# The first chunk of a three-layer interaction network: order of its copies and of its second layer

### What does this kernel compute?

```python
e = jnp.stack([tbl_0[ids[:, 0]], ..., tbl_38[ids[:, 38]]], axis=1)   # 512 x 39 x 16
h = x = e
for i, (W, b) in enumerate(zip(Ws, bs)):                             # three layers of 128
    Wr = W.reshape(39, h.shape[1], 128)
    z = jnp.einsum('bfd,bgd->bfgd', x, h)
    cur = relu(jnp.einsum('bfgd,fgl->bld', z, Wr) + b[None, :, None])
    if i != 2:
        h, direct = cur[:, :64], cur[:, 64:]
    else:
        direct = cur
    outs.append(direct)
z = jnp.concatenate(outs, axis=1).sum(-1)                            # 512 x 256
h = relu(concatenate([z, dense_ctx], axis=1) @ W_top1 + b_top1)
h = relu(h @ W_top2 + b_top2)
y = h @ W_top3
```

### What does the change do?

For the first chunk only, the order of work changes on all engines. SyncE issues all five `xrep` groups of chunk 0 ahead of the store of chunk 1 and of chunk 1's `xa` and `xb`; before, it issued one group, the store, one group, chunk 1's `xa` and `xb`, then three groups. TensorE, ScalarE and VectorE do layer 2 of chunk 0 ahead of layer 0 of chunk 1. GpSimd gathers chunk 3 ahead of its first arithmetic; VectorE takes one product of chunk 1 from it.

```diff
             load_first_x0()
             load_xrep(0, 0, range(0, 1))
+            load_xrep(0, 0, range(1, NG1))
             store_x(0, 1)
-            load_xrep(0, 0, range(1, 2))
             stored_x(0, 1)
             load_x0(0, 1)
-            load_xrep(0, 0, range(2, NG1))
             store_x(1, 0)
...
+                    if first and q == 0:
+
+                        sp.wait_ge(pre_stored, 16)
+                        sp.sem_inc(copies_begun, 1)
+                        load_xrep(0, 1, range(NG1 - 1))
+                        stored_x(1, 0)
+                        load_x0(1, 0)
+                        store_x(1, 1)
+                        load_xrep(0, 1, range(NG1 - 1, NG1))
+                        continue
...
             pool.wait_ge(ids_in, 32)
-            for c in range(3):
+            for c in range(4):
                 begin_gather(c // 2, c % 2)
                 gather(c % 2, range(NG))
...
                     if start:
+                        rest_b(1, 0, 1)
+                        rest_b(2, 0, 1)
                         product(1, 0)
                         product(1, 1)
-                        rest_b(1, 0, 1)
+                        rest_b(2, 0, 3)
                         rest0(pool, 1, 0)
-                        product(1, 2)
-
-                        begin_gather(1, 1)
-                        gather(1, range(NG))
-                        rest_b(2, 0, 1)
+
                         product(2, 0)
                         product(2, 1)
-                        rest_b(2, 0, 3)
+                        rest_b(1, 1, 1)
                         rest0(pool, 2, 0)
                         product(2, 2)
                         rest0(pool, 2, 1)
-                        rest_b(1, 1, 1)
                         product(2, 3)
...
-                    else:
+
+                    dve.wait_ge(h2_ready, (c + 1) * 2)
+                    stage(2, c, q)
+                    if first and q == 0:
 
                         dve.wait_ge(lo0_made, 1)
                         rest0(dve, 1, 1)
-
-                        dve.wait_ge(hi0_made, 3)
+                        product0(dve, 2, z0[:, 0])
+
                         dve.wait_ge(lo0_made, 2)
                         product0(dve, 3, z0[:, 1])
                         rest0(dve, 1, 2)
                         rest0(dve, 1, 3)
-
-                    dve.wait_ge(h2_ready, (c + 1) * 2)
-                    stage(2, c, q)
...
-                    layer12(1, c, (w12_in, 64) if first and q == 0 else (direct01_ready, c * 2 + 1))
+                    if first and q == 0:
+
+                        layer12(1, 0, (w12_in, 64))
+                        layer12(2, 0, (direct01_ready, 1))
+                        layer0(1, (direct01_ready, 2))
+                        continue
+                    layer12(1, c, (direct2_ready, 1) if known(c, 1) else (direct01_ready, c * 2 + 1))
...
+                    if start:
+                        for g in range(NG1):
+                            split12(1, 0, g)
+                        layer1(0, 0)
+                        for g in range(NG1):
+                            split12(2, 0, g)
+                            if g >= 3:
+                                split0(1, g - 3)
+                        layer2(0, next(banks))
+                        split0(1, 2)
+                        split0(1, 3)
+                        layer0(1, 1)
+                        continue
...
```

More of the change, by code:

```diff
@@ L368, in pair @@
                         load_x0(i + 1, q)
-                    if first and q == 0:
-                        sp.wait_ge(pre_stored, 16)
-                        sp.sem_inc(copies_begun, 1)
                     load_xrep(i1, q1, early)
@@ L748, in pair @@
                     end = last and q == 1
-                    layer12(1, c, (w12_in, 64) if first and q == 0 else (direct01_ready, c * 2 + 1))
+                    if first and q == 0:
[4 more added lines that the diff above has]
+                    layer12(1, c, (direct2_ready, 1) if known(c, 1) else (direct01_ready, c * 2 + 1))
                     if not end:
-                        layer0(c + 1, (direct01_ready, 1) if first and q == 0 else (direct2_ready, c))
+                        layer0(c + 1, (direct01_ready, 3) if known(c, 1) else (direct2_ready, c))
                     else:
@@ L884, in pair @@
                     start = first and q == 0
+                    if start:
[11 more added lines that the diff above has]
+                        continue
                     for g in range(NG1):
                         split12(1, c, g)
-                        if start and g >= 2:
-                            split0(1, g - 2)
                         if known(c, 1):
-                            if g in (0, 2):
-                                split0(2, 2 + g // 2)
-                        elif g == 0 and not start and not (last and q == 1):
+                            if g < K0:
+                                split0(2, g)
+                        elif g == 0 and not (last and q == 1):
                             split0(c + 1, 3)
-                        if g == 2 and not start:
+                        if g == 2 and not known(c, 1):
                             layer2(c - 1, layer2_bank[0])
-                    if start:
-                        split0(1, 3)
                     layer1(c, q)
-                    if not last and not start:
+                    if not last:
                         split0(c + 2, 0)
@@ L906, in pair @@
                             layer0(c + 1, 1 - q)
-                        if g in (1, 4) and not last and not start:
+                        if g in (1, 4) and not last:
                             split0(c + 2, 1 + g // 4)
-                        if g >= 3 and start:
-                            split0(2, g - 3)
                     layer2_bank[0] = next(banks)
```

### What did one profiled run look like?

One profiled execution on the slowest core, in us unless ns is written; L12 is line 12 of the kernel. 1 busy time (PEld: TensorE's weight loads), 2 busy tenths in 40 slices (PEclk: granted clock), 3 DMA queues, 4 the chain that ended last, 5 costly groups with the idle time before them and its releaser, 6 DMA issues.

```text
span 654.7 us, 7691 instructions
## 1 busy us (share of the span) xinstructions
PE 614.7 (94%) x1949; PEld 365.3 (56%) x1949; DVE 545.0 (83%) x495; ACT 300.4 (46%) x347; POOL 485.2 (74%) x331
## 2 busy tenths in 40 slices
PE   0765999999999999999999999999999999999998
PEld 0223655456565656556665656565566656565553
DVE  0444986998989898998989898989989899989881
ACT  0322453635455454536355454645364554534333
POOL 6757798989988888979898888889788864802120
PEclk9986999999999999999999999999999999999999
DMA  7689598796969789696969698785959595947500
GB/s 226 157 215 261 153 253 247 184 243 157 259 138 256 193 201 244 160 249 140 257 140 258 153 234 210 203 245 147 257 137 256 143 252 153 218 104 186 135 1 0
DMA packets 101717, 124.75 MB, mean 191 GB/s; under 512 B 41531, under 2 KB 44475, under 8 KB 101446
## 3 DMA queue, kind: packets, MB, share of 16 engines
q1 hardware_dynamic: 96582, 123.29, 72.7%
q0 software_dynamic: 5120, 1.29, 1.6%
HBM read 121.55 MB, written 2.98 MB: 190 GB/s over the span
## 4 chain that ended last, share of the span: by engine, by line
PE 76%; POOL 14%; issue 4%; DMA 2%; SPq 2%; DVE 1%; ACT 1%; POOLq 0%; ACTq 0%
PE acc L712 35%; PE acc L688 29%; PE acc L670 10%; POOL emb L412 6%; POOL hl L257 3%; POOL z L249 3%; POOL hlb L430 2%; PE zs L784 1%; DMA xrep<-xT 1%; SPq L320 1%; DMA emb<-table,rows_sb 1%; SPq L342 1%; PE zs L732 1%; DVE zs L507 1%; DVE zf L507 1%
## 5 line engine op out<-in xcount | busy, mean ns | idle before, releaser
L688 PE MATMUL acc<-hl,w_sb 128*128 128x512 f32 (+1 forms) x640 | 244.1, 498 | 1.4 <-ACT hl L832 1.4
L507 DVE TENSOR_TENSOR zf<-xrep,h 128x1024 f32<-128x1024 f32 x160 | 193.8, 1211 | 48.0 <-ACT h L802 30.7
L832 ACT CAST hl<-zs 128x1024 fp32r<-128x1024 f32 x112 | 113.6, 1014 | 185.0 <-DVE zs L507 146.1
L412 POOL DMA_INDIRECT emb<-table,rows_sb x160 | 156.1, 976 | 55.4 <-issue 41.4
L688 PEld LDWEIGHTS acc<-hl,w_sb 128*128 128x128 f32 (+1 forms) x640 | 120.7, 190 | 106.1 <-issue 78.5
L712 PE MATMUL acc<-zf,w1f_sb 128*128 128x512 f32 x320 | 154.5, 606 | 13.1 <-DVE zf L507 13.1
L430 POOL TENSOR_TENSOR hlb<-zb,hlb 128x1024 fp32r<-128x1024 f32 x48 | 114.1, 2377 | 68.2 <-ACT hlb L825 67.9
L712 PE MATMUL acc<-zf,w2f_sb 128*128 128x512 f32 x320 | 150.8, 593 | 1.1 <-DVE zf L507 1.0
L535 DVE TENSOR_TENSOR hl<-zs,hl 128x1024 fp32r<-128x1024 f32 x112 | 136.3, 1217 | 17.6 <-ACT hl L832 17.5
L507 DVE TENSOR_TENSOR zs<-xrep,h 128x1024 f32<-128x1024 f32 x112 | 136.8, 1222 | 0.0
L257 POOL TENSOR_TENSOR hl<-z,hl 117x1024 fp32r<-117x1024 f32 (+1 forms) x57 | 120.8, 2121 | 6.6 <-ACT hl L814 6.6
(11 more groups left out here) (41 smaller groups left out, 148.7 us busy)
## 6 DMA issues: line engine op xcount, KB each, us to landing
xrep<-xT SPq DMA_DIRECT2D x304, 256.0 KB, 5.3
xb<-xT SPq DMA_DIRECT2D x112, 234.0 KB
xrep<-xT SPq DMA_DIRECT2D x32, 128.0 KB
xa<-xT SPq DMA_DIRECT2D x16, 234.0 KB
emb<-table,rows_sb POOLq DMA_INDIRECT x160
xT<-emb SPq DMA_DIRECT2D x16, 72.0 KB, 2.3
pre_dram<-xrep SPq DMA_DIRECT2D x1, 1024.0 KB, 7.7
xrep<-pre_dram SPq DMA_DIRECT2D x1, 1024.0 KB, 9.3
```

The source lines that it names most:

```text
L412: pool.indirect_dma_start(out=emb[0:n, q, g, :], out_offset=None, in_=table, in_offset=bass.IndirectOffsetOnAxis(ap=rows_sb[0:n, q, g:g + ...
L507: dve.tensor_tensor(dst, in0, h_of[layer][:].unsqueeze(1).to_broadcast([P, H, CN]), ALU.mult).then_inc(made, 1)
L688: mm = pe.matmul(bank[:], w[0:rows, part_w, g, u, :], parts[0:rows, part_z, u, :], start=False, stop=(stop and u == H - 1))
L832: act.copy(hl[:, made[0] % HL_RING, 0], zs[:, made[0] % 2]).then_inc(hi_made, 1)
```

### How long did it take before?

| | us |
|---|---|
| median of 3 runs (lowest to highest) | 657.67 (656.75 to 658.01) |
| the profiled execution | 656.5 |
| its span | 654.7 |
| TensorE (PE) busy | 614.7 (94%) |
| VectorE (DVE) busy | 545.0 (83%) |
| GpSimd (POOL) busy | 485.2 (74%) |
| ScalarE (ACT) busy | 300.4 (46%) |

### What did the forecast say?

TensorE was taken as the bound, busy nearly always past the first chunks, so its idling at the start counts. The 9 us gain is more than taken back: 10 to near 20 us lost in sum, 12 taken; 670 us, 659 to 679.

### What happened to the run time?

Run time went up by 3.8%.

The changed kernel takes 682.69 us (681.69 to 683.72), the kernel before 657.84 us beside it: a ratio of 1.0381, interval 1.0361 to 1.0402, or 25 us slower. The profiled span is 681.3 us against 654.7.

What follows compares the result with a forecast made beforehand.

Steps and rivals of the forecast that it cites:

- The arrival of the copies: Chunk 0's start: last operand group estimated at about 54 us instead of 63.72, a gain of some 9 us.
- The store's place in the queue: Chunk 1's store behind the copies: issued at 41 us, landing at 44 us if it passes them, near 55 if not.
- the worse case: Store doesn't pass the queued copies, landing near 55 us; chunk 1's layer 1 starts at 104 us; near 20 us lost.
- GpSimd's order: Chunk 3's gather, needing the store, precedes chunk 0's first layer-1 low half (61 to 71 us); layer 1 ends 65 to 76.
- The waits between the layers: Chunk 0: layer 0 of chunk 1 no longer fills the wait between layers 1 and 2; two new waits, 3 us or more.
- The loss within chunk 1: Chunk 2's operands load late; chunk 4's gather at 116 us or later, against 104.26, holds up chunk 1's layer-2 low halves.
- the better: Store passes the queued copies, landing at 44 us; chunk 1's layer 1 starts at 92 us; 10 us lost in sum.

### Why the prediction had the direction right and the size wrong

The prediction said 670 us, 659 to 679; the kernel took 682.69 us. The main cause, outright: doing layer 2 of the first chunk ahead of the next layer 0 costs 18.8 us by itself (677.14 us against 658.38 with the layer order, and what goes with it on the other engines, alone changed; copies and store as before, the gather behind the first low half; the halves are the rounded high and low parts into which a product is split). With that order the earlier copies of chunk 0's replicated rows give back 9.9 us (667.24 us), and the gather of chunk 3, placed ahead of the first low half and waiting for the store that those copies push back, takes 15.5 us (682.69 us). These three make up the whole loss because each is counted from the one before, and the sizes hold for this order of counting only: in the old order of layers the same copies, moved alone, cost 11.4 us (669.79 us).

- **The arrival of the copies was right, what they bring only in part.** The last group of chunk 0's replicated rows was put at 54 us, and their gain at 9 us; the trace has 54.37 instead of 63.72 us. With the new order of layers and the gather out of the way the copies brought 9.9 us, but with the old order they cost 11.4 us, since chunk 1's operands came behind them.
- **The store's place in the queue was left open, and that was the first step to fail.** The prediction put the landing of chunk 1's store at 44 us if it passes the queued copies and near 55 us if not, and took a sum nearer to the first (12 us, of a range of 10 to 20). It landed at 55.6 us. The Trainium skill, "DMA: Bandwidth & Descriptors" (Queues, rings and completion order), says that on each DMA engine descriptors of a ring are consumed in ring order; the trace agrees in that the store landed behind the last group of copies (54.37 us). The store, in three pieces of 6 to 72 KB, took 7.56 us to issue (42.95 to 50.51 us) and 5 us more to land. In the kernel before, asked for 5.7 us after the four copies ahead of it, the same store issued in 1.50 us. With the worse case the forecast would have been near 678 us, so this step makes some 8 of the 13 us missed.
- **GpSimd's order was right.** Because the gather needed that store and stood ahead of the low half, TensorE waited 15.84 us, and layer 1 of chunk 0 ended at 77.9 us, where 65 to 76 was said. With only the gather moved behind that half, the wait was gone and the kernel took 667.24 us.
- **The waits between the layers were right in kind.** Before, layer 0 of chunk 1 ran while ScalarE and VectorE turned layer 1's sums into layer 2's first operands. Without it TensorE waits 2.76 us ahead of layer 2 and 2.76 us ahead of chunk 1's layer 1, where 3 us or more each was said, and its matmuls in between are busy for 22.8 instead of 20.8 us at a granted clock of 0.92; in all 7.3 us from one layer 1 to the next. Chunk 1 was to start at 92 to 104 us; it started at 106.33.
- **The loss within chunk 1 was put in the wrong place and undersized; this is the second step that failed.** It was known that chunk 2's layer-0 operands can be loaded only behind chunk 1's last products, and chunk 4's gather was put at 116 us or later, against 104.26 before. It came at 130.29. The prediction had that gather hold up the low halves of chunk 1's layer 2; TensorE ran the first of these at 150.55 us without a wait. It lost most in layer 1 (27.0 us against 18.1) and waited 2.97 us ahead of layer 2 for a product of VectorE. The sums left 8 to 10 us for chunk 1 (20 less the 12 by which it starts later in the worse case, 10 less 0.4 in the better), and 11.1 were measured, and much the same in each kernel with the new layer order that kept its loads and ScalarE's order (51.4 to 53.0 us for 41.3). The load starts at 100.33 us instead of 70.39, GpSimd waits 14.0 us for it, ScalarE, in order, waits with a high half of chunk 2 ahead of casts that chunk 1 needs, and chunk 3's load comes late in its turn (126.79 us instead of 100.75). Without chunk 2's load chunk 1 took 47.4 us and the kernel 676.37 us; with ScalarE's order changed and the load left, the wait only moved and the kernel took 686.69 us. So the late load is shown as the cause of some 5 of the 11.1 us; that chunk 3's late load makes most of the rest is read from the trace.

The waits in layer 0 of chunk 1 were read from the trace and not tried alone; nor were the two 2.76 us waits separated from the late load, beyond what the stage windows show. Nor was GpSimd's new order tried alone: it stands idle for 13.94 us until 85.14 us, for a low half of chunk 0's layer 2 that the change put ahead of chunk 1's first products. The operands of these, asked for at 55.73 us, were there at about 67 us, an estimate by the 11.1 us that the same load took with the copies alone moved. VectorE waits 1.71 us for the low half behind them, ahead of the products on which chunk 2's load hangs; what this costs in all stays open.

### What carries over to other kernels?

Work that seems to stand in the way between two dependent layers may be what covers the turnaround of the other engines: before moving it, look what TensorE would wait for in its absence. When copies are moved ahead of others on one issuing engine, follow the pushed-back copy through everything that waits for it in program order, up to the chunk after next, and look at buffers that are freed by the moved work. A gather that waits for a store should not stand ahead of arithmetic that is ready. And measure the parts of a change in each other's presence: the same copies cost 11.4 us in the old order of layers and gave 9.9 us in the new one.

### What did the runs show of the hardware that was not expected?

**The clock took part of the loss.** TensorE's work is the same 1949 matmuls, yet it is busy for 621.6 us instead of 614.7. In the chunk-1 stage the granted clock is 0.85 of full against 1.00 before, and busy time rises from 38.51 to 44.67 us (+6.2) while idle time rises from 2.83 to 7.76 us (+4.9): in this stage the slower matmuls cost more than the waits. The first four `zf` matmuls of chunk 1, behind a 2.76 us wait, spread over 3.75 us at a granted clock of 0.50, against 1.88 us at 1.00 in the kernel before: half the speed. The clock was 1.00 in the layer 0 ahead of that wait and 0.79 in the mean of the wait, so it fell while TensorE stood still. The Trainium skill, "TensorE: Matmul & The Clock Gate" (Part 1: The HAM clock gate), names 1.2 and 2.4 GHz as the two levels, which agrees with that factor of two: 0.50 is the lower. Not every such wait was followed by the lower clock: with the layer order alone changed, four `zf` matmuls behind a wait of 2.99 us took 1.95 us, at 1.00.

**A store issues slowly behind a long queue.** Right behind the 21 copies SyncE spent 7.56 us on three store instructions, 6.65 us of it on the second, of 6 KB; with the copies alone moved it was 7.58 us. Before, 5.7 us after the last of four copies, the same three took 1.50 us. The third piece, asked for only at 50.09 us, landed last, at 55.6 us. Whether the slow issue or the copies ahead kept the store was not told apart.
